# One output projection between logits and weighted values, one behind them, in a fused recurrence, feed-forward and attention kernel

## The diff under test

On TensorE, in pairs 2 to 14, one projection goes between the logits and the weighted values and the other one between the weighted values and the transposed outputs; pair 15 has its second projection behind the transposed outputs, and the product that stood between the last pair and the last block's projections is gone. The projection gets a second wait, for the copies of the transposed exponentials out of banks 4 and 5. On VectorE, one residual now stands ahead of the normalization and one behind it (in pair 15 both stay behind it).

```diff
@@ VectorE, pairs(i, kind)
                     if not (kind == BLOCKS - 1 and k == 1):
                         soften(i * 2 + (k + 2), (k + 1) % 2)
-                    normalize(i * 2 + k)
+                    if kind == BLOCKS - 1 and k == 1:
+                        normalize(i * 2 + k)
+                        residual(i - 1, 2 * k, 4)
+                    else:
+                        if kind > 0:
+                            residual(i - 1, 2 * k, 4)
+                        normalize(i * 2 + k)
                     if kind > 0:
-                        for j in range(2):
-                            residual(i - 1, 2 * k + j, 4 + j)
+                        residual(i - 1, 2 * k + 1, 5)
@@ TensorE
-            def out_projection(blk, c, bank):
+            def out_projection(blk, c, bank, a):
                 wait(pe, "oT_done", 2 * blk + 2)
+                wait(pe, "PT_ready", a * 2 + 2)
...
             for a in range(PAIRS):
+
                 transposed_exponentials(a)
                 if a < PAIRS - 1:
                     logits(a + 1)
-                weighted(a)
-                if a < 2:
-                    keep_clock(2)
+                    if a >= 2:
+                        out_projection(a // 2 - 1, 2 * (a % 2), 4, a)
+                    weighted(a)
+                    if a >= 2:
+                        out_projection(a // 2 - 1, 2 * (a % 2) + 1, 5, a)
+                    else:
+                        keep_clock(2)
+                    transposed_outputs(a)
                 else:
-                    for j in range(2):
-                        out_projection(a // 2 - 1, 2 * (a % 2) + j, 4 + j)
-                transposed_outputs(a)
-            keep_clock(1, bank=2)
+                    weighted(a)
+                    out_projection(a // 2 - 1, 2 * (a % 2), 4, a)
+                    transposed_outputs(a)
+                    out_projection(a // 2 - 1, 2 * (a % 2) + 1, 5, a)
             for c in range(KC):
                 if c == 2:
                     pe.wait_ge(S["y_done"], KC * (BLOCKS - 1))
-                out_projection(BLOCKS - 1, c, (6, 7, 4, 5)[c])
+                out_projection(BLOCKS - 1, c, (6, 7, 4, 5)[c], PAIRS - 1)
```

## The program it belongs to

```python
# x: (32, 64, 512), 16 heads of 32; q, k are rms-normed, v is not
logits = jnp.einsum('bhqd,bhkd->bhqk', q, k) * d ** (-0.5)
attn = jax.nn.softmax(logits, axis=-1)
o = jnp.einsum('bhqk,bhkd->bhqd', attn, v)
o = jnp.swapaxes(o, 1, 2).reshape(b, n, dim)
y = o + o @ W_out
# then: an fp8 linear layer with ONE scale, max|y| over everything, and x + result
```

## Baseline

| what | value |
|---|---|
| median of 3 runs | 838.77 us (837.62 to 840.17) |
| profiled execution: time / span | 841.3 us / 839.3 us |
| granted TensorE clock, mean | 0.989 |
| PE busy over the whole span | 789.5 us (94%) |
| DVE / ACT busy over the whole span | 675.8 us (81%) / 493.7 us (59%) |
| PE / DVE busy from 700 to 740 us | 37.30 / 29.54 us of 40 |
| PE / DVE busy from 740 to 780 us | 36.90 / 25.80 us of 40 |
| clock granted, 700 to 740 / 740 to 780 us | 0.96 / 0.87 |
| start of PE's transposes of exponentials, pairs 4 to 15 | 705.08, 715.76, 722.68, 729.61, 736.68, 747.22, 754.15, 761.07, 768.00, 780.11, 790.93, 797.86 us |

### Profiler output for the unedited kernel

How to read it: one execution, slowest core, us unless ns; L and a number is a source line. 1 busy time by engine, 2 the same in 40 slices (tenths; PEclk the granted TensorE clock), 3 DMA queues, 4 the chain that set the end, 5 groups by cost and what they waited for, 6 DMA issues and landing times.

```text
span 839.3 us, 47834 instructions
## 1 busy us (share of the span) xinstructions
PE 789.5 (94%) x18732; PEld 572.7 (68%) x18732; DVE 675.8 (81%) x2767; ACT 493.7 (59%) x1350; POOL 263.9 (31%) x434
## 2 busy tenths in 40 slices
PE   4978799999999999999999999999999988999996
PEld 2545467777777777777778777777764557877762
DVE  2889888999999999999989999999953257767557
ACT  1688665667676666667667666767666232222215
POOL 1002224344425334443534434352544510000000
PEclk9999999999999999999999999999999999999899
DMA  5944011111111111111111111111121121110145
GB/s 174 352 160 158 20 38 36 25 47 36 48 24 48 38 33 45 38 41 29 50 36 34 47 29 45 35 49 31 29 85 40 39 75 35 36 40 27 39 164 201
DMA packets 51380, 53.62 MB, mean 64 GB/s; under 512 B 10508, under 2 KB 36108, under 8 KB 50700
## 3 DMA queue, kind: packets, MB, share of 16 engines
q1 hardware_dynamic: 51212, 51.03, 20.1%
HBM read 34.21 MB, written 12.58 MB: 56 GB/s over the span
## 4 chain that ended last, share of the span: by engine, by line
PE 81%; DVE 7%; DMA 4%; issue 3%; ACT 2%; SPq 2%; DVEq 0%; POOL 0%; POOLq 0%; ACTq 0%
PE PS L1131 73%; DMA big<-in_w_T 3%; PE PS L1276 2%; PE PS L1330 2%; PE PS L1226 2%; PE PS L1247 1%; PE PS L1355 1%; DMA W_c<-in_coupling_T 1%; ACT wo L535 1%; DVE big L774 1%; DMA x_tok<-in_x 1%; DVE big L1120 1%; DVE big L1112 1%; DVE z L926 0%; DVE row_max L1040 0%
## 5 line engine op out<-in xcount | busy, mean ns | idle before, releaser
L1131 PE MATMUL PS<-W_c,tanhT 128*32 128x128 f32 x8192 | 274.3, 275 | 23.7 <-DMA W_c<-in_coupling_T 12.5
L1131 PEld LDWEIGHTS PS<-W_c,tanhT 128*32 128x32 f32 x8192 | 222.3, 110 | 50.7 <-ACT tanhT L694 31.1
L1131 PE MATMUL PS<-W_x,arena 128*32 128x256 f32 (+1 forms) x3088 | 210.4, 381 | 1.5 <-ACT arena L617 1.4
L694 ACT ACTIVATE tanhT<-qT 128x64 f32<-128x64 f32 x510 | 102.2, 247 | 169.4 <-DVE qT L932 167.3
L1131 PEld LDWEIGHTS PS<-W_x,arena 128*32 128x32 f32 (+1 forms) x3088 | 97.7, 110 | 43.8 <-issue 2.5
L449 POOL TENSOR_TENSOR small<-small,minus_half 128x16 f32<-128x16 f32 x32 | 96.8, 3026 | 3.6 <-POOL small L445 2.0
L932 DVE STREAM_TRANSPOSE qT<-z 128x64 f32<-128x64 f32 x384 | 69.7, 219 | 0.0
L1131 PE MATMUL PS<-wo,r1T 128*32 128x512 bf16 x1024 | 67.2, 379 | 1.1 <-DVE x L958 0.7
L1131 PE MATMUL PS<-wo,W_c 128*128 128x256 f32 x256 | 67.3, 422 | 0.3 <-issue 0.3
L1131 PE MATMUL PS<-wo,arena 128*32 128x512 bf16 x1024 | 66.7, 379 | 0.0
L878 DVE SCALAR_TENSOR_TENSOR cubic<-sq,z 128x128 f32<-128x128 f32 x192 | 54.5, 284 | 12.4 <-ACT sq L528 12.2
(11 more groups left out here) (150 smaller groups left out, 1377.1 us busy)
## 6 DMA issues: line engine op xcount, KB each, us to landing
big<-in_w_T SPq DMA_DIRECT2D x2, 4096.0 KB, 18.1
arena<-in_x SPq DMA_DIRECT2D x64, 64.0 KB, 2.0
q_tok<-q_ring SPq DMA_DIRECT2D x256, 16.0 KB, 1.8
x_tok<-in_x SPq DMA_DIRECT2D x64, 64.0 KB, 2.0
x_dram<-x SPq DMA_DIRECT2D x64, 64.0 KB, 1.7
v_dram<-v_tok SPq DMA_DIRECT2D x64, 64.0 KB, 1.6
W_x<-v_dram SPq DMA_DIRECT2D x64, 64.0 KB, 2.2
big<-x_dram SPq DMA_DIRECT2D x2, 2048.0 KB, 11.9
```

The costliest lines, as they stand in the source:

```text
L694: nc.scalar.activation(tanhT[:, half(i)], qT[:, half(i)], ACT.Tanh, scale=(IN_SCALE[1:] + [1.0])[stage]).then_inc(S["tanh_ready"], 1)
L1131: return nc.tensor.matmul(o, a, b, start=start, stop=stop)
```

## A guess before measuring

The prediction took TensorE to set the pace in the attention stage, with slack on VectorE. Its terms summed as 838.8 + 3.9 - 0.9 - 16.4 + 1.5 = 826.9 us; it predicted 827 us, range 823 to 842.

## Timing with the edit

The kernel now needs 1.5% less time.

| | before | after |
|---|---|---|
| median | 839.47 us (837.62 to 840.29, 4 runs) | 827.76 us (825.68 to 828.61, 4 runs) |
| ratio of the two | | 0.985, 95% interval 0.9822 to 0.9878 |
| profiled execution: time / span | 841.3 / 839.3 us | 825.68 / 823.8 us |
| granted clock, mean | 0.989 | 0.996 |
| start of pair 2 to start of pair 15 | 690.60 to 797.86: 107.26 us | 690.12 to 783.30: 93.18 us |

The profiled runs are 15.5 us apart, the medians 11.7 us: the profiled run of before was one of its slower ones, that of after its fastest. So the traces tell where the time went, and the medians how much it is. "Start" is again the first transpose of a pair's exponentials.

A forecast was written before the change was run, and what follows sets the result against it.

The forecast's parts named there:

- The stops cost 16.4 us and nearly all of it comes back: Attention pairs 4 to 14: four pairs with TensorE stops of nearly 2 us lose 16.4 us over the usual 6.92; counted as -16.4.
- Instruction supply running dry: Logits and weighted values back to back, 128 tiny products, outrun supply; a projection between gives 1.66 us to catch up.
- The other way out: Rival: stops come by instruction count and only move to other pairs; 841.8 us; slower was given 0.24.
- A pair grows by 0.3 us because its transposes wait for VectorE: Residual ahead of normalization delays transposed outputs about 0.3 us; each of 13 pairs takes about 7.2 us: +3.9 us.
- The last pair saves 0.9 us: Last pair: second projection hides ScalarE's copy and one idle product is gone: -0.9 us.
- 1.5 us of stops that remain: Allowance of +1.5 us for TensorE stops in the attention pairs that remain after the change.

## Afterwards

### Why the prediction was right

The time fell by 11.7 us, from 839.47 to 827.76 us; 827 us was forecast. The main cause is that four stops of TensorE inside the weighted values are gone, each of 1.7 to 2.0 us, together with the stretches at half clock that followed them: 16.4 us in the profiled run of before. The way to the number was right in its large terms and wrong in one cause, and that it came out within 1 us is partly luck, as the last paragraph of this section says.

**The stops cost 16.4 us and nearly all of it comes back: this held in the traces.** In the profiled run of before, pairs 4, 8, 12 and 13 take 10.7, 10.5, 12.1 and 10.8 us against 6.92. The stops themselves are 1.82 + 1.74 + 1.92 + 2.01 = 7.5 us. The two projections behind each take 5.41, 5.36, 6.57 and 5.41 us in place of 3.72, another 7.9 us, at a granted clock between 0.53 and 0.88 in the profile's stretches of 4 us, which mix 1.2 and 2.4 GHz; about 1 us more went in the weighted values themselves. After the change all pairs from 2 to 14 run at a granted clock of 1.00 and the longest takes 7.36 us.

**Instruction supply running dry as the reason: this held as far as the runs reach.** The stops fall at steps of 256 TensorE instructions, and each has a 16.4 KB instruction packet that moved 2.4 to 2.7 us before TensorE went on. Moving the stream by 128 instructions moved the stops of the old order to pairs 6, 10, 11 and 14, after 42, 50, 20 and 58 matmuls of the weighted values; all four places had been computed beforehand, the last two as possible ones. A boundary in the weighted values costs about 2 us when the 128 quick instructions of the logits run straight into them and it falls 20 or more matmuls in. With sixteen slow idle matmuls between the two and nothing else reordered, none of 13 pairs stopped, though by count boundaries still fell deep in the weighted values of five of them. The Trainium skill, page "Runtime: NRT & Kernel Launch", section "Instruction fetch mechanics", calls the cost of crossing such a block mostly hidden; the trace agrees for most crossings and disagrees for these four, with 1.74 to 2.01 us each. That the next block came late is still an inference, as the packets moved 0.4 to 0.8 us before the stops began. Why the delay is just this long, and why a boundary 8 or 16 matmuls into the weighted values (pairs 5 and 9) costs nothing or 0.2 us, is not settled.

**The other way out, that the stops come by the instruction count whatever stands around them and only move to other pairs: its first half is true, its end did not happen.** The stops do come by the count. But with the changed order, at two alignments half a block apart, no stop reached 0.6 us (827.76 and 827.96 us), though boundaries fell in the middle of the weighted values, after 28, 32 and 38 matmuls. The old order had four stops at both alignments.

**A pair grows by 0.3 us because its transposes wait for VectorE: this step failed in its cause, and nearly held in size.** A pair grew by 0.22 us, 2.9 us over 13 pairs where 3.9 was forecast. With VectorE's old order put back, its normalization ended 0.4 us before the transposed outputs and the pair still took 7.14 us. The time is TensorE's: it stands 0.33 us between a 128x128 product and the first 64x64 weight load, a step that the old order did not have between logits and weighted values. The same 0.33 us stood behind the idle products. Why the pair grew by 0.22 and not by 0.33 us was not followed further. The Trainium skill, page "TensorEngine Tiling (Array Packing)", section "Key Properties", says that changing the tiling mode drains TensorE; the trace agrees at this step (0.33 us) and at the one from full transposes to the logits (0.20 us, where a semaphore is also waited for), but shows under 0.1 us from the logits' tiles of 32x64 to those of 64x64. The forecast had VectorE itself right: the normalization was to end 6.44 us into the pair (722.2 less 715.76) and ended 6.43 us in (717.98 less 711.55). What it missed is that TensorE would come later of itself, 6.49 us into the pair in place of 6.27, and so had nothing to wait for.

**The last pair saves 0.9 us, by hiding ScalarE's copy and leaving out an idle product: this held.** Before, the idle product and the wait for that copy behind it took TensorE from 804.63 to 805.59 us; now the projections follow at once. From the start of pair 15 to the end of the kernel the time fell from 41.44 to 40.50 us.

**1.5 us of stops that remain: too much in the trace.** The 13 pairs took 93.18 us, 0.36 us over 13 x 7.14. The sum in the traces is -17.3 (all that pairs 2 to 14 had lost over 6.92 us each) + 2.9 + 0.4 = -14.0 us for these pairs, which is their 107.26 less 93.18 us but for rounding. With -0.9 for the last pair and 0.5 us that lay ahead of pair 2, where nothing was changed, the traces are 15.5 us apart.

**Where luck comes in.** The forecast took the stops' cost from a profiled run of 841.3 us and subtracted it from a median of 838.8 us. It expected 11.9 us less in all and the medians show 11.7, but the traces show about 15 us for the same terms: the growth of the pairs was put 1.0 us too high and the remaining stops 1.1 us too high, and the profiled run of before was 1.8 us above its median, that of after 2.1 us below. Other executions of the kernel before took from 836.14 us, at a mean granted clock of 0.994, to 843.4 us, at 0.987, so what the stops cost seems to vary from one execution to the next; only one of them was traced.

### What to carry to other kernels

Where TensorE runs through some 170 or more very short instructions in a row (the earliest of the long stops came after 64 logits and 20 weighted values, 168 instructions), look for idle time whose releaser is "issue", and check whether it recurs at a fixed number of instructions; if so, lay slow products that the kernel has anyway among the short ones. Count what such a stop does to the clock behind it: here that was 7.9 us beside 7.5 us of stops. A change of tile size has its own price (0.33 us at this step), so split long work once and not more often than the stops ask for.

### What the runs showed of the hardware

- An fp32 product shows as two matmuls and two weight loads (8 idle products were 16 matmuls of 207 ns, 3.32 us). A count of instructions or a cost per product has to start from the trace.
- 128 matmuls of 64x64 by 33 columns on one tile and into one place of PSUM took 10.15 us, 79 ns each; 64 of them spread over tiles and places take 1.02 us from first to last load, 16 ns each. The granted clock from 684 to 692 us, which is most of the second half of that run and 2 us behind it, was 0.51, though TensorE is shown busy throughout (8.00 of 8 us).
- TensorE's instructions come in blocks of 256 (16.4 KB): the kernel moved 148 packets on the instruction queue, and 149 once 256 instructions were added.
- Stops of 1.65 to 2.3 us were followed by a lower granted clock eleven times of twelve, in three traces of the old order; behind one of 1.87 us the clock stayed at 1.00. Stops up to 0.6 us lowered it nowhere in this stage.
